# A different order of the start-up work in a two-layer gated cross-attention kernel

### Which function is being tuned?

```python
x = x + jnp.tanh(g_xattn[0]) * _L0_xattn_ref(_layernorm(x, axis=-1), ctx_1024, ctx_1024, mask, W_q, W_k, W_v, W_proj, b_proj)
...
def _L0_xattn_ref(queries, keys, values, mask, W_q, W_k, W_v, W_proj, b_proj):
    Q = (queries @ W_q.T).reshape(b, sq, N_HEADS, D_HEAD).transpose(0, 2, 1, 3)
    K = (keys @ W_k.T).reshape(b, -1, N_HEADS, D_HEAD).transpose(0, 2, 1, 3)
    V = (values @ W_v.T).reshape(b, -1, N_HEADS, D_HEAD).transpose(0, 2, 1, 3)
    scores = jnp.einsum('bhqd,bhkd->bhqk', Q, K) / scale
    scores = jnp.where(mask, scores, NEG_INF)
    attention = jax.nn.softmax(scores, axis=-1)
    heads_out = jnp.einsum('bhqk,bhkd->bhqd', attention, V)
    out = heads_out.transpose(0, 2, 1, 3).reshape(b, sq, D_MODEL) @ W_proj.T + b_proj
```

### What was edited?

Batch 1 of the first layer is normalised in step -3, three slots behind batch 0 (it was step -2). Batch 0's rows are turned ahead of its key projection. The row of ones is written into the key stacks, and the two biases are loaded, at slot (-1, 0); the biases are added to the rows of batches 0 and 1 in slots (-1, 5) and (-1, 6). The loads are in the order in which they are used, and batch 2's are issued at (-2, 14), not at (-1, 2). The middle and low part of batch 1's queries move from slot 5 to slot 8 of its head work, behind the maxima of three heads of batch 0. GpSimd's constants in V are written at the very start, and TensorE gets 12 warm-up matmuls ahead of batch 0's values.

```diff
+def norms_at(L, s, k):
+    if s == -3:
+        steps = [(0, k + 6)] + ([(1, k + 3)] if L == 0 else [])
+    else:
+        steps = [(s + 3, k)] if s + 3 < NB and (L, s) != (0, -2) else []
+    return [(b, kk) for b, kk in steps if 6 <= kk <= 10]
+def loads_at(L, s, k):
+    return k == 2 and (L, s) not in ((0, -2), (0, -1))
+def mid_at(L, b):
+    return 8 if (L, b) == (0, 1) else 5
+def rows_first(L, b):
+    return (L, b) == (0, 0)
...
# TensorE's slot
+                if kk == (0 if rows_first(L, b) else 1):
+                    pe_xn(L, b)
                 if kk == 0:
                     pe_keys(L, b)
-                if kk == 1:
-                    pe_xn(L, b)
...
                 if kk == 13:
+                    if (L, b) == (0, 0):
+                        pe_warm(5, 12)
                     pe_values(L, b)
...
# ScalarE
+        def act_biases():
+            scalar.dma_start(bias_row[:, 0, :], spread(a["b0"], D)).then_inc(s_g, 16)
+            scalar.dma_start(bias_row[:, 1, :], spread(a["b1"], D)).then_inc(s_g, 16)
         def act_setup():
-            scalar.dma_start(bias_row[:, 0, :], spread(a["b0"], D)).then_inc(s_g, 16)
-            scalar.dma_start(bias_row[:, 1, :], spread(a["b1"], D)).then_inc(s_g, 16)
-            act.wait_ge(s_g, 64)
+            act.wait_ge(s_g, 32)
...
+                if kk == (0 if rows_first(L, b) else 1):
+                    act_xt(L, b)
                 if kk == 0:
                     act_split(L, b, 0)
-                if kk == 1:
-                    act_xt(L, b)
...
             act_setup()
-            act_ones(0)
             for s, k in slots(0):
+                if (s, k) == (-1, 0):
+                    act_biases()
+                    act_ones(0)
                 act_slot(0, s, k)
...
# VectorE's slot
-                if kk == 5:
+                if kk == mid_at(L, b):
                     dve_mid(L, b, 1)
...
-            if 0 <= s + 3 < NB:
-                kk = k if s > -3 else k + 6
+            for b, kk in norms_at(L, s, k):
                 if L == 0 and kk == 6:
-                    dve_any(s + 3)
-                if 7 <= kk <= 10:
-                    dve_head_norm(L, s + 3, kk)
+                    dve_any(b)
+                if kk >= 7:
+                    dve_head_norm(L, b, kk)
...
# GpSimd
-                if kk in (2, 5):
-                    pool_low(L, b, int(kk == 5))
+                if kk in (2, mid_at(L, b)):
+                    pool_low(L, b, int(kk > 2))
...
+            for b, kk in norms_at(L, s, k):
                 if kk == 8:
-                    pool_rstd(L, s + 3)
-                if kk == 10:
-                    pool_bias(L, s + 3)
+                    pool_rstd(L, b)
+                if kk == 10 and (L == 1 or b >= 2):
+                    pool_bias(L, b)
...
             pool_setup()
+            for i in range(3):
+                pool_values(0, i)
             for s, k in slots(0):
-                if (s, k) == (-3, 4):
+                pool_slot(0, s, k)
+                if (s, k) == (-1, 5):
                     pool_biases()
-                pool_slot(0, s, k)
-                if (s, k) == (-2, 2):
-                    for i in range(3):
-                        pool_values(0, i)
+                    pool_bias(0, 0)
+                if (s, k) == (-1, 6):
+                    pool_bias(0, 1)
...
# SyncE's slot
+            if (L, s, k) == (0, -3, 0):
+                for b in range(2):
+                    sp_load_rows(L, b)
+                    sp_load_mask(b)
+                    if b == 0:
+                        sp_weight(L, "k")
+                    sp_load_ctx(L, b)
+                    if b == 0:
+                        sp_weight(L, "q")
+                sp_weight(L, "v")
+                sp_weight(L, "o")
...
-            if 0 < s + 3 < NB and k == 2:
+            if 0 < s + 3 < NB and loads_at(L, s, k):
...
+            if (L, s, k) == (0, -2, 14):
+                sp_load_rows(L, 2)
+                sp_load_mask(2)
+                sp_load_ctx(L, 2)
...
-                    if kk == (4, 6, 6)[part]:
+                    if kk == (4, mid_at(L, b) + 1, mid_at(L, b) + 1)[part]:
                         sp_stack(L, b, 1, part)
```

More of the change, by code:

```diff
@@ L762, in build, with spread @@
         pe_program()
+        def spread(v, n):
+            return v.rearrange("(o n) -> o n", o=1).broadcast_to([128, n])
+        def act_biases():
+            scalar.dma_start(bias_row[:, 0, :], spread(a["b0"], D)).then_inc(s_g, 16)
+            scalar.dma_start(bias_row[:, 1, :], spread(a["b1"], D)).then_inc(s_g, 16)
         def act_setup():
-            def spread(v, n):
-                return v.rearrange("(o n) -> o n", o=1).broadcast_to([128, n])
             scalar.dma_start(gates[:, 0:2], spread(a["g_xattn"], 2)).then_inc(s_g, 16)
             scalar.dma_start(gates[:, 2:4], spread(a["g_ffn"], 2)).then_inc(s_g, 16)
-            scalar.dma_start(bias_row[:, 0, :], spread(a["b0"], D)).then_inc(s_g, 16)
-            scalar.dma_start(bias_row[:, 1, :], spread(a["b1"], D)).then_inc(s_g, 16)
-            act.wait_ge(s_g, 64)
+            act.wait_ge(s_g, 32)
             scalar.activation(tg[:, :], gates[:, :], ACT.Tanh).then_inc(s_tg, 1)
@@ L1777, in sp_slot @@
         def sp_slot(L, s, k):
-            if s == -3 and k == 0:
+            if (L, s, k) == (0, -3, 0):
[9 more added lines that the diff above has]
+                sp_weight(L, "o")
+            if (L, s, k) == (1, -3, 0):
                 sp_load_rows(L, 0)
-                if L == 0:
-                    sp_load_mask(0)
                 sp_weight(L, "k")
```

### What does the profiler show before the change?

One profiled execution on the slowest core, in us unless ns is written; L12 is line 12 of the kernel. 1 busy time (PEld: TensorE's weight loads), 2 busy tenths in 40 slices (PEclk: granted clock), 3 DMA queues, 4 the chain that ended last, 5 costly groups with the idle time before them and its releaser, 6 DMA issues.

```text
span 1296.4 us, 25218 instructions
## 1 busy us (share of the span) xinstructions
PE 1217.3 (94%) x9291; PEld 861.2 (66%) x9291; DVE 894.7 (69%) x2673; ACT 710.1 (55%) x1195; POOL 480.8 (37%) x675
## 2 busy tenths in 40 slices
PE   5799999999999989999999989999999999889998
PEld 5466677666766664444448866676776776578987
DVE  2687667886777646589999856768868777542333
ACT  1355555555655537889984326666566666522221
POOL 5344334443343100057100424343643643322555
PEclk8899999999999989999999999999999999899999
DMA  5523334233432023000003654354464442137973
GB/s 157 147 72 89 97 96 127 80 87 104 123 104 66 12 80 101 1 1 1 1 1 115 188 155 119 99 165 132 139 169 119 121 136 59 51 141 231 312 199 39
DMA packets 121941, 137.23 MB, mean 106 GB/s; under 512 B 12881, under 2 KB 116427, under 8 KB 121797
## 3 DMA queue, kind: packets, MB, share of 16 engines
q1 hardware_dynamic: 112176, 126.25, 32.8%
q0 software_dynamic: 7296, 8.15, 3.4%
q10 hardware_dynamic: 2346, 1.22, 0.4%
HBM read 58.42 MB, written 27.36 MB: 66 GB/s over the span
## 4 chain that ended last, share of the span: by engine, by line
PE 55%; DVE 5%; issue 3%; ACT 2%; POOL 1%; SPq 1%; DMA 1%; ACTq 0%; POOLq 0%; DVEq 0%
PE PS L621 14%; PE PS L667 5%; PE PS L424 5%; PE PS L364 5%; PE PS L635 4%; PE PS L407 4%; PE PS L383 4%; PE PS L482 2%; PE PS L676 2%; PE PS L456 2%; PE PS L371 2%; DVE NM L1058 1%; ACT P L788 1%; PE PS L465 1%; PE PS L500 1%
## 5 line engine op out<-in xcount | busy, mean ns | idle before, releaser
L788 ACT ACTIVATE P<-PS 128x512 f32<-128x512 f32 x512 | 302.6, 601 | 169.8 <-PE PS L410 100.9
L1055 DVE CUSTOM_DVE_ANT_0 MX<-PS,NQ 128x256 bf16<-128x256 f32 x512 | 192.6, 418 | 68.1 <-PE PS L383 67.8
L407 PE MATMUL PS<-QS,KS 99*128 99x256 bf16 x1024 | 226.9, 275 | 8.5 <-ACT P L788 7.5
L1058 DVE TENSOR_REDUCE NM<-PS 128x2 f32<-128x512 f32 x256 | 173.4, 685 | 71.6 <-PE PS L383 69.8
L383 PE MATMUL PS<-KS,QS 96*128 96x256 bf16 x1024 | 197.0, 275 | 22.5 <-DVE NM L1055 14.3
L383 PEld LDWEIGHTS PS<-KS,QS 96*128 96x128 bf16 x1024 | 87.3, 98 | 87.8 <-DVE NM L1055 26.0
L424 PE MATMUL PS<-P,V 128*32 128x256 f32 x2048 | 139.4, 390 | 1.5 <-ACT P L788 1.5
L407 PEld LDWEIGHTS PS<-QS,KS 99*128 99x128 bf16 x1024 | 95.3, 99 | 54.9 <-ACT P L788 21.0
L410 PE MATMUL PS<-NK,identb 128*128 128x256 bf16 x512 | 128.0, 275 | 0.0
L621 PE MATMUL PS<-XNT,wup 128*128 128x512 f16 x576 | 124.9, 379 | 0.0
L621 PEld LDWEIGHTS PS<-XNT,wup 128*128 128x128 f16 x576 | 56.2, 98 | 67.4
(11 more groups left out here) (234 smaller groups left out, 2479.5 us busy)
## 6 DMA issues: line engine op xcount, KB each, us to landing
KS<-PP SPq DMA_DIRECT2D x192, 128.0 KB, 3.0
QS<-PP SPq DMA_DIRECT2D x192, 128.0 KB, 2.4
WH<-in_wex SPq DMA_DIRECT2D x16, 768.0 KB, 7.7
WG<-in_wex SPq DMA_DIRECT2D x10, 768.0 KB, 5.2
bufd<-bias_row SPq DMA_DIRECT2D x5, 1032.0 KB, 12.1
XE<-bufd SPq DMA_DIRECT2D x32, 129.0 KB
XB<-in_x SPq DMA_DIRECT2D x16, 256.0 KB, 2.7
CT<-in_ctxT SPq DMA_DIRECT2D x16, 256.0 KB, 3.1
```

The source lines that it names most:

```text
L407: ins = tensor.matmul(o, t.KS[b % 3][0:99, h, 128 * kt:128 * kt + 128], t.QS[b % 3][0:99, h, :], start=True, stop=(L == 1))
L788: scalar.activation(t.P[h % 8][:, :, :], PS[:, h % 2, :].rearrange("p (k n) -> p k n", k=2), ACT.Exp).then_inc(s_ex, 1)
L1055: ins = vector.tensor_tensor_reduce(t.MX[:, 2 * (h % 2) + qt, :], PS[:, bk, 256 * qt:256 * qt + 256], t.NQ[b % 4][:, qt, :], -1.0, 1.0e30, ...
L1058: ins = vector.tensor_reduce(nm[:, :, h], PS[:, bk, :].rearrange("p (t n) -> p t n", t=2), X, ALU.max, negate=True)
```

### What were the times without the change?

| what | value |
|---|---|
| time, median of 3 runs | 1299.26 us (1297.58 to 1300.76) |
| time of the profiled execution | 1297.77 us |
| span of the profiled execution | 1296.4 us |
| TensorE matmuls busy | 1217.3 us, 94% of the span |
| VectorE, ScalarE, GpSimd busy | 69%, 55%, 37% |
| TensorE busy from 10 to 20, 20 to 30, 30 to 40 us | 5.51, 4.49, 6.03 us |
| TensorE busy from 70 to 90 us | 19.12 us |

### What did the forecast say?

TensorE, 94% busy, was taken to hold the span, with the change acting in the first 50 us: 2.5 + 5.5 + 2.3 + 1.5 = 11.8 us, less 1 to 1.5, gave 10.6 us gained: 1288.6 us, range 1284.5 to 1293.0.

### What happened to the run time?

The edit hardly moved the run time (-0.24%).

The changed kernel takes 1294.80 us (median of 7 runs, 1293.99 to 1295.99) against 1297.73 us of the kernel before on the same chip (7 runs, 1296.89 to 1300.76): a ratio of 0.9976, 95% interval 0.9966 to 0.9986. It is faster by 2.9 us, where 10.6 us were forecast.

What follows compares the result with a forecast made beforehand.

Steps and rivals of the forecast that it cites:

- the first two terms: Start-up: ScalarE's split of the first keys earlier, 2.5 us; TensorE's wait before turning batch 1's rows gone, 5.5 us.
- these terms: Start-up gains: first keys' split 2.5 us, batch 1's rows 5.5 us, first maximum no longer behind the query conversion 2.3 us.
- The step that failed first: Start-up, at 42.31 us: a mask load awaited 1.46 us starts earlier, worth 1.5 us.
- the price of the bias work: GpSimd's bias work among the maxima, before the third batch's normalisation: costs 1 to 1.5 us together with batch 1's mask.
- The strongest way to the other side: Start-up: late biases on GpSimd hold the third batch, TensorE's clock falls, over 11 us lost, near 1302 us; slower 0.03.

### Why was the prediction right in its direction and wrong in its size?

The forecast was 1288.6 us (1284.5 to 1293.0); measured were 1294.80 us, faster, as forecast, but by 2.9 us and not by 10.6. The main cause is that the start-up's gain did not survive the first 16 maxima. It is 10.45 us at the first maximum of batch 0 and 5.6 us at the first transposed scores, from which the exponentials start, because batch 2's mask, the low clock and GpSimd's bias work now held what followed. With the mask loaded at the start alone, the first transposed scores came 3.3 us earlier, in part as the clock stayed full there; with the clock held by dummy matmuls (their result is not used) and the biases behind the maxima as well, they came 10.61 us ahead of the kernel before. That kernel, which also had dummy matmuls at the second layer's start, took 1287.58 us, 0.992 of the kernel before. A second loss, of 3.7 us, came at the second layer's start. Point by point:

- The first keys' split was put at about 12 us and started at 12.86: 1.7 us gained of 2.5. Batch 0's normalisation ended at 10.4 us, where it ended at 9.0, since batch 1's mask now stands between its two halves (the mask's reduction, at 9.37).
- The wait for batch 1's rows went, as said, and the first scores moved from 32.84 to 24.87 us, 8.0 us, the sum of the first two terms. That the two agree is luck. The turning of batch 1's rows moved by 10.7 us (27.14 to 16.41), and 2.8 of them were lost again on the way to the scores: TensorE then waited 1.56 us for ScalarE, and ScalarE 1.79 us for the copies of batch 0's keys, a wait that the forecast did not have, while batch 1's values gained from the clock (1.99 us in place of 3.26). Putting the query part's conversion behind three maxima gave 2.5 us where 2.3 were forecast. Up to the first maximum the sum of these terms, 10.3 us, met 10.45.
- The step that failed first: "A mask load, awaited 1.46 us at 42.31, starts earlier", entered as 1.5 us gained. It starts 11.9 us earlier, but the maximum that needs it moved forward as well, and the load took 7.3 us from issue to landing in place of 3.1. It cost a wait of 3.98 us. It stands on SyncE's queue behind the copies of batch 1's keys, six of 128 KB. The Trainium skill ("DMA: Bandwidth & Descriptors", Queues, rings and completion order) says that each DMA engine consumes a queue's descriptors in ring order; the trace agrees, as the last of these copies, the rows and the mask, issued in this order, landed at 32.78, 34.07 and 34.65 us. But the place behind the copies does not explain the 7.3 us: in the kernel before the load stood behind six such copies too, and the last of them landed 2.4 us after its issue, here 6.8. What is new is the bias loads that the change itself moved here, on ScalarE's queue: 0.30 MB between 26 and 30 us, against 0.53 MB on SyncE's. By bytes alone they are about 1.5 us at the 205 GB/s that the two moved together, an estimate; no run took them away, so their part is not shown.
- The other term that was mis-sized is the price of the bias work, 1 to 1.5 us together with batch 1's mask. In the changed kernel the bias work is hidden behind the late mask. With the mask early, TensorE stood 2.4 to 2.85 us for GpSimd, and moving the biases behind the maxima brought the first transposed scores 1.0 us forward, set against the same start-up at the full clock (1.7 against a trace at the low clock). With the 0.8 us of the first point that makes 1.8 to 2.5 us, so the term was too small.
- The clock was not in the sum. From 28.5 to 42.2 us it was at its 1.2 GHz level, after maxima between which TensorE idled 0.3 to 0.7 us in every slot, and batch 2's keys took 3.74 us in place of 1.99. These gaps alone do not decide it: with the mask loaded at the start they were the same, and the clock stayed full until 37.5 us. Nor was the kernel before free of the low level: it had it at 17.1 to 20.5, 24.0 to 30.8 and 37.6 to 44.4 us.
- "Nothing behind the start-up is changed, so the rest should move forward whole" held for 400 us: the changed kernel was 5.0 us ahead at 88 us and 4.95 at 471 us. It failed at two places. The end of the first layer gave 1.9 us more, since the kernel before had lost its clock there (an output projection of 3.78 us). The second layer's start took 3.7 us: 1.7 us by a longer wait for two transfers, 1.8 us by keys at the low clock behind it. The transfers were late as SyncE took 5.42 us in place of 4.13 to issue six key copies ahead of them. With dummy matmuls at this place the keys kept the full clock, and it took 0.6, 1.5 and 1.9 us in three traces. But the kernel before, with dummy matmuls at the first layer's end and nothing else, lost 3.1 us there, so this loss needs no new start-up order: an earlier arrival there need not be kept.
- The strongest way to the other side, GpSimd holding the third batch, did occur, at the split of the maxima in front of that batch's keys, for the 1.0 to 1.7 us that it was worth and not for 11.

The time of the best kernel, 10.6 us below the kernel before, equals the forecast gain partly by luck, as the lead was not carried unchanged: in its trace it was 10.4 us at 88 us, 12.4 at the end of the first attention and 8.6 at 1178 us.

What stays open: why SyncE took 8.5 to 9.8 us over the twelve stack copies at the second layer's start in the other traces and 8.0 in that of the kernel before, whether that trace is the usual one for its kernel, and how much of the time's spread comes from such places. Time and clock go together: of 24 runs of the kernel before, the 13 with a mean granted clock of 0.986 or less took 1300.47 us in the median, the other 11 1297.38. The total times of the runs with one edit to the changed kernel overlap with that of the changed kernel; their places were told apart by traces of one execution each.

### What carries over to other kernels?

Moving a start-up forward pulls each load's deadline forward with it, so price every load again at its new place in the queue: what is issued behind bulk copies lands behind them (the mask behind the last copy, by 1.9 us here). Look also at what other queues load at that time. When a wait is removed, look for the waits that ended just before it (here the mask, GpSimd, the clock) and move those as well, or only half of the gain is carried. A gain that is carried whole through a steady stretch can still end at the next place where TensorE waits for transfers, as its clock may fall there.

### What did the runs show of the hardware?

The same instructions in the same order had the clock fall in one execution and not in the next. With the mask loaded at the start and dummy matmuls among the first maxima, batch 2's keys took 1.99 us in one trace; in another, with an identical start-up, they took 3.09 us, after waits for GpSimd of 2.44 and 2.59 us. The Trainium skill ("TensorE: Matmul & The Clock Gate", What's actually happening) says that what watches TensorE's activity runs free of the kernel's start; these two traces agree with it, though two cannot show it. The kernel before with dummy matmuls at the first layer's end gained 1.6 us at that place and was slower by 3.45 us in all: its trace lost 3.1 us at the second layer's start and 3.5 behind, so a few such places can outweigh a small change.

The time that SyncE takes to issue the second layer's stack copies is not constant: six copies of keys took 4.13 us in the kernel before and 5.42 us in the changed one, where the last copy alone took 1.94 us and the DMA engines moved 26 GB/s from 763.4 to 764.4 us. No run here shows why.

In the changed kernel and the five made from it, all with the bias loads on ScalarE's queue at 25 us, the last of batch 1's key copies landed 5.6 to 6.8 us after its issue; in the kernel before, with nothing on that queue, the last copy ahead of the mask took 2.4 us. That the bias loads are the reason is not shown.
